# Value matmuls of two key tiles issued together, with nine exponential buffers, in attention with float32r scores

## What was changed

The key tiles are taken in pairs. Both tiles of a pair are held back until the trip in which the second one ends, so that TensorE issues the value matmuls of two tiles, eight banks, one behind the other. Nothing is computed that was not computed before. The buffers for exponentials go from six to nine, and the point at which one comes free is that of the last tile of the pair.

```diff
-PROBS = 2 * DEPTH
+PROBS = 3 * DEPTH
+TOGETHER = 2
...
     tile_trip = [max(trip_of[b] for b, _ in x[2]) for x in tiles]
+    assert all(n % TOGETHER == 0 for n in tiles_before)
+    together = lambda i: range(i // TOGETHER * TOGETHER, (i // TOGETHER + 1) * TOGETHER)
+    tile_trip = [max(tile_trip[j] for j in together(i)) for i in range(TILES)]
     ends = [[i for i in range(TILES) if tile_trip[i] == t] for t in range(T)]
 
-    used_by = [max(i + 1 for i, x in enumerate(tiles) if any(trip_of[b] <= t for b, _ in x[2])) for t in range(T)]
+    used_by = [max(together(i)[-1] + 1 for i, x in enumerate(tiles) if any(trip_of[b] <= t for b, _ in x[2])) for t in range(T)]
```

## The computation

```python
dot = jnp.einsum('bhqd,bhkd->bhqk', q, k) / jnp.sqrt(jnp.float32(s))
att = jax.nn.softmax(dot, axis=-1)
out = jnp.einsum('bhqk,bhkd->bhqd', att, v)
# layer b, ahead of the softmax:
attn = attn + bias[None, :, :, :]      # -inf above the diagonal
```

## Baseline

| what | before |
|---|---|
| time, median of 3 runs | 4067.51 us (4050.78 to 4070.44) |
| profiled execution: time / span | 4065.7 us / 4063.9 us |
| TensorE busy | 3533.9 us, 87% |
| ScalarE busy | 3056.4 us, 75% |
| VectorE busy | 1016.3 us, 25% |
| mean granted TensorE clock | 0.934 of full speed |

### Its profile

One profiled execution on the slowest core, in us unless ns is written; L12 is line 12 of the kernel. 1 busy time (PEld: TensorE's weight loads), 2 busy tenths in 40 slices (PEclk: granted clock), 3 DMA queues, 4 the chain that ended last, 5 costly groups with the idle time before them and its releaser, 6 DMA issues. The chain is left out here.

```text
span 4063.9 us, 60981 instructions
## 1 busy us (share of the span) xinstructions
PE 3533.9 (87%) x22104; PEld 1291.1 (32%) x22104; DVE 1016.3 (25%) x2078; ACT 3056.4 (75%) x3002; POOL 299.4 (7%) x201
## 2 busy tenths in 40 slices
PE   6599999999999999999974696699999998996297
PEld 3222222222222222222223463323233232234154
DVE  6600000000000000000026434412324123136642
ACT  3399999999999999999951112499898998992011
POOL 3300000000000000000010342000000000001043
PEclk9799999999999999999987898799899998998599
DMA  5710003000120003000021344712212122014133
GB/s 175 206 28 14 14 13 61 14 14 8 35 46 8 14 14 65 9 14 14 10 73 62 93 104 147 232 22 51 50 34 54 28 43 58 14 28 136 38 100 71
DMA packets 154759, 225.13 MB, mean 55 GB/s; under 512 B 23312, under 2 KB 97680, under 8 KB 152208
## 3 DMA queue, kind: packets, MB, share of 16 engines
q1 hardware_dynamic: 142160, 204.19, 18.2%
q0 software_dynamic: 12288, 16.79, 2.5%
HBM read 127.30 MB, written 76.55 MB: 50 GB/s over the span
## 5 line engine op out<-in xcount | busy, mean ns | idle before, releaser
L836 ACT ACTIVATE a_probs<-a_scores 128x1024 f32<-128x1024 f32 (+1 forms) x1756 | 1861.6, 1469 | 35.4 <-PE a_scores L816 35.1
L796 PE MATMUL a_sums<-a_probs,a_values 128*32 128x512 f32 x8192 | 1102.5, 611 | 6.4 <-ACT a_probs L836 3.1
L836 ACT ACTIVATE b_probs<-b_scores 128x1024 f32<-128x1024 f32 (+1 forms) x908 | 967.6, 1308 | 53.5 <-DVE b_scores L872 27.5
L816 PE MATMUL a_scores<-a_q_split,a_k_split 50*128 50x512 f32 x4096 | 871.6, 462 | 80.2 <-ACT a_probs L836 41.5
L816 PEld LDWEIGHTS a_scores<-a_q_split,a_k_split 50*128 50x128 f32 x4096 | 376.2, 187 | 1026.9 <-ACT a_probs L836 857.9
L796 PE MATMUL b_sums<-b_probs,b_values 128*32 128x512 f32 (+3 forms) x4608 | 582.9, 586 | 4.0 <-ACT b_probs L836 2.0
L816 PE MATMUL b_scores<-b_q_split,b_k_split 50*128 50x512 f32 (+3 forms) x2304 | 467.9, 446 | 92.9 <-ACT b_probs L836 43.2
L858 DVE COPY a_out_sb<-a_sums 128x512 f32<-128x512 f32 x32 | 22.1, 692 | 1764.0 <-PE a_sums L796 1764.0
L816 PEld LDWEIGHTS b_scores<-b_q_split,b_k_split 50*128 50x128 f32 x2304 | 216.8, 190 | 570.1 <-ACT b_probs L836 434.6
L872 DVE TENSOR_TENSOR b_scores<-b_scores,b_band 128x256 f32<-128x256 f32 (+2 forms) x560 | 181.7, 398 | 687.8 <-PE b_scores L816 686.9
L796 PEld LDWEIGHTS a_sums<-a_probs,a_values 128*32 128x32 f32 x8192 | 161.7, 108 | 355.6 <-issue 333.6
(11 more groups left out here) (317 smaller groups left out, 2033.4 us busy)
## 6 DMA issues: line engine op xcount, KB each, us to landing
qk_parts<-a_part SPq DMA_DIRECT2D x64, 256.0 KB, 4.0
qk_parts<-b_part SPq DMA_DIRECT2D x64, 256.0 KB, 3.9
a_k_split<-qk_parts SPq DMA_DIRECT2D x96, 128.0 KB, 4.3
a_w<-in_w SPq DMA_DIRECT2D x24, 512.0 KB, 5.1
b_k_split<-qk_parts SPq DMA_DIRECT2D x96, 128.0 KB, 4.3
b_w<-in_w SPq DMA_DIRECT2D x24, 512.0 KB, 4.6
a_X<-in_x SPq DMA_DIRECT2D x16, 512.0 KB, 7.8
values<-a_v SPq DMA_DIRECT2D x8, 1024.0 KB, 4.4
```

The costliest lines, as they stand in the source:

```text
L796: last = nc.tensor.matmul(sums[h * 2 * HD:(h + 1) * 2 * HD, lo:lo + w], values[:, k, h * 2 * HD:(h + 1) * 2 * HD], probs[trip % PROBS][:, ...
L816: last = nc.tensor.matmul(scores[t % DEPTH][:, at:at + w], k_split[head_rows(h, ROWS), h // 2, k * P:(k + 1) * P], q_split[head_rows(h, RO ...
L836: nc.scalar.activation(probs[t % PROBS][:, 0:n * QW], scores[t % DEPTH][:, 0:n * QW], ACT.Exp).then_inc(exp_done, 1)
```

## A guess before measuring

The prediction took ScalarE to set the pace in steady layer a, TensorE close behind. Burst shortages +10 us, diagonals +16 us and TensorE's savings -12 us gave about +14 us, 4082 us, range 4035 to 4150.

## Timing with the edit

New time over old: 1.0167, so slower.

| what | before | after |
|---|---|---|
| time, median of 4 runs each | 4068.93 us | 4133.58 us (4123.11 to 4139.93) |
| ratio to before, 95% interval | | 1.0167 (1.0130 to 1.0203) |
| profiled execution: time / span | 4065.7 us / 4063.9 us | 4136.44 us / 4134.6 us |
| TensorE busy | 3533.9 us | 3477.5 us |
| ScalarE busy | 3056.4 us | 3074.8 us |

The kernel became slower by about 1.7%. All of it lies in attention: 21 us in layer a and 49 us in layer b, against 70.7 us between the two spans. TensorE is busy for 56 us less in a kernel that is slower, so the change does save TensorE time.

A forecast was written before the change was run, and what follows sets the result against it.

The forecast's parts named there:

- the slower side: Whole kernel: slower by over 0.5%, chance 0.36, against 0.39 for within 0.5% and 0.25 for faster by over 0.5%.
- ScalarE sets the pace in the steady part of layer a: Steady layer a: ScalarE busy all 200.00 us with 190 exponentials, 1.05 us each; TensorE close behind at 194.74 us.
- Half as many turns between scores and values save TensorE 0.1 to 0.2 us for every eight banks: Between score and value matmuls: about 0.12 us of each turn is fixed, so half the turns save TensorE 0.1 to 0.2 us.
- TensorE's savings buy nothing while ScalarE is saturated, and gain 12 us where ScalarE waits for TensorE: Attention: savings buy nothing on a saturated ScalarE; out of its idle 35 us (layer a) and 54 us (b), -12 us.
- The burst leaves almost no slack, and every one in layer a falls short by 0.02 us, +10 us: Layer a: refill chain of 3.0 to 3.1 us against 3.16 us for seven banks; 512 bursts 0.02 us short, +10 us.
- 32 diagonals of layer b at 0.5 us, +16 us: Near layer b's diagonals: VectorE's bias must also fit into the small slack; 32 diagonals at 0.5 us, +16 us.
- The slower end: every burst short by 0.1 us, 4150 us: Strongest way to a slower end: all 800 bursts short by 0.1 us, adding 80 us, about 4150 us.

## Looking back

### Why the prediction was right in range and wrong in a step

The measured 4133.58 us lies in the predicted 4035 to 4150 us, but away from the 4082 us that was called likeliest, and on the slower side, which was given 0.36. That it lies in the range is in part luck: the granted clock, the largest part of the loss, stood nowhere in the sum.

A bank is the scores of 128 keys by 512 queries of one head, a trip the two or three banks that ScalarE turns into exponentials at once, and a burst the value matmuls of a pair of key tiles, eight banks, in a row. The diagonals are the trips of layer b to which VectorE adds the bias. The lower clock is 1.2 GHz, full clock 2.4 GHz.

**The main cause.** The change takes work off TensorE that TensorE did not need to be rid of. TensorE then waits for a free score buffer, in layer a up to 0.86 us at a time, and is granted 1.2 GHz in place of 2.4 in stretches in the middle of the work. In the fall that was looked at closely, a pair's values take 3.60 us in place of 1.92, and ScalarE, which sets the pace, runs dry for 1.64 us. In layer a the clock falls twelve times amid the groups of heads, each time right behind a wait of 0.83 to 0.86 us, and in the kernel before it falls there never. About 40 of the 70 us lost lie in trips at the lower clock, 26 us away from the diagonals, in both layers, and 14 us just behind them. That share is counted from the traces. That a less busy TensorE costs time in this way was shown separately: when the kernel before, its order untouched, was given a quarter less to multiply in the values of most pairs of tiles, it took 4163.30 us, 2.5% more. Its pace at full clock did not change (453.9 ns a bank); its time at the lower clock in layer a went from 59 to 327 us.

- *ScalarE sets the pace in the steady part of layer a.* Right: it is busy 200.00 of 200 us before. After the change it is too where the clock holds, but with 189 exponentials in place of 190, as TensorE now delays some by a little.
- *Half as many turns between scores and values save TensorE 0.1 to 0.2 us for every eight banks.* Right: sixteen value matmuls in a row took 1.85 us where twice eight took 2.00. The Trainium skill, TensorEngine Tiling (Array Packing), section "Key Properties", says that a change of tiling mode drains TensorE. The 0.15 us saved on each turn less agrees with that.
- *TensorE's savings buy nothing while ScalarE is saturated, and gain 12 us where ScalarE waits for TensorE.* Wrong, and this is the step that failed. The saved time turned into waits of TensorE for a free score buffer, 115 us in layer a where it was 42, and with them came the lower clock: about +40 us in place of -12. When matmuls of zeros were added in TensorE's gaps of the changed kernel, the twelve falls amid the groups of layer a were gone, and time at the lower clock fell from 69 to 28 us in layer a and from 131 to 95 us in layer b. The Trainium skill, TensorE: Matmul & The Clock Gate, section "A second HAM failure mode: psum-queue depth-cycling", tells of a kernel that cycles through PSUM banks, whose TensorE idles briefly so often that its clock swings between the two levels and loses throughput. The waits of 0.86 us and the 3.60 us burst here agree with it.
- *The burst leaves almost no slack, and every one in layer a falls short by 0.02 us, +10 us.* Right in size, and that by luck. At full clock the kernel lost 2.7 ns a bank, which is 0.02 us a burst: 10 us in layer a, and 14 us over both layers. But the chain that was added up, 3.0 to 3.1 us, fits into the 3.16 us that seven banks were said to take, so the shortage was a guess beside it. Nor is every burst short: in the stretch from 700 to 1080 us, of the 24 trips over which the pattern repeats, seven bursts long, four take 0.07, 0.06, 0.03 and 0.01 us more than before, and the others take what they took. With the second tile's values cut to half the columns, the pace at full clock was back at 454.0 ns. With some 0.35 us of added matmuls in the same chain, it rose to 477.1 ns.
- *32 diagonals of layer b at 0.5 us, +16 us.* About right in size: the trips on them took 10 us more, which no run splits into bias and clock. The starts of the groups added 6 us, which the sum did not have.
- *The slower end: every burst short by 0.1 us, 4150 us.* The time came near to it by another way. The bursts were short by a fifth of that, on average.

Not the cause: nine buffers in place of six, and nothing else, changed nothing (4063.79 us). Holding the values back without a long burst, the second tile one trip behind the first, took 4085.59 us, 0.5% more than before. There the clock did not fall in the steady part of layer a, and the extra 22 us were in layer b, 13 of them in the first eight trips of the groups. So up to 20 us of layer b's 49 may belong to the later release of buffers and sums rather than to the savings of TensorE.

Open: the share of the clock is not settled by a run, as both attempts to fill the gaps brought a cost of their own (4222.85 and 4181.25 us). Nor does a wait always bring a fall. In the changed kernel the 0.86 us wait comes back every 25.6 us between 800 and 1000 us, at full clock throughout, and the same wait at 1474.73 us was followed by a fall.

### What to carry to other kernels

Time saved on an engine that isn't the slowest need not be free: it becomes waiting, and on TensorE here some of the waits were followed by work at half the clock, just when the score buffers were running out. So ask of a change that relieves a TensorE already kept waiting by another engine what its granted clock will do, and look at the clock by short stretches, since a mean that went from 0.934 to 0.926 hid it. Count the chain from the freed buffer to its refill against what the other engine can eat meanwhile: here the sum from the rows left 0.06 to 0.16 us to spare, and yet in the pattern of seven bursts four came late, the latest by 0.07 us. A sum over average trips does not settle a margin that small.

### What the runs showed of the hardware that was not expected

- Less work, more time: with a quarter less to multiply in the values of most pairs of tiles, and nothing else changed, layer a went from 1889.5 to 1976.0 us. Its mean granted clock from 800 to 1000 us was 0.91 where it had been 1.00.
- Waits well under a microsecond are enough to go with falls of the clock: in layer a from 800 to 1000 us TensorE's longest wait ahead of its score matmuls was 0.33 us in the kernel before and 0.57 us with the second tile one trip later, both at full clock throughout, and 0.77 us in the run with less work, whose clock fell again and again. In the changed kernel with its gaps filled, waits of up to 1.08 us in that stretch brought no fall, so it isn't the longest wait alone.
- Matmuls of zeros count as work for the clock: added in the gaps, they took the falls amid the groups of layer a from twelve to none, though TensorE's other work was spread over more time, 477.1 ns a bank at full clock in place of 456.8.
